# Three entries of a row gathered to its own partition instead of five, and two shared chunks a tile instead of one

## The edit

J falls from 5 to 3, so 13 of the 16 ranks can go to shared places; each tile has CH = 2 chunks of 128 places, and `pick`, `pickT`, `got`, `slot` and what follows them are made for E = 8 chunks a group instead of 4. A group has 12 own and 8 shared gathers instead of 20 and 4. The four comparisons that made `pickT` are one instruction over all chunks. On GpSimd, `rstds(g + 2)` stands ahead of a group's gathers instead of between its second and third tile. The copy `hid` is gone: ScalarE's tanh reads psW itself, and TensorE waits for that tanh before it writes psW anew. Parts in which only a name or a view changes are left out.

```diff
@@ -33,8 +33,10 @@
     RANKS = 16
-    J = 5
+    J = 3
     X = RANKS - J
+    CH = 2
+    E = R * CH
     EXPBITS = 0x7F800000
@@ -66,13 +68,13 @@
         colcode = sb("colcode", [1, CELL], f16)
-        onesrow = sb("onesrow", [1, P])
         onesf = sb("onesf", [P, P])
+        onesrow = onesf[0:1, :]
         meanw = sb("meanw", [P, 1])
-        colno = sb("colno", [P, P], f16)
+        colno = sb("colno", [P, CH * P], f16)
         rowno = sb("rowno", [P, P], f16)
         colid = sb("colid", [P, 1])
-        negslot = sb("negslot", [P, X])
+        negslot = sb("negslot", [P, CH, X])
         nowhere = sb("nowhere", [P, RANKS])
@@ -93,7 +95,8 @@
         NTB = 3
-        tab = [sb(f"tab{b}", [P, R, TW]) for b in range(NTB)]
+        taball = sb("taball", [P, NTB, R, TW])
+        tab = [taball[:, b] for b in range(NTB)]
         vmean = sb("vmean", [1, TW])
...
@@ -131,37 +133,38 @@
         ends = sb("ends", [P, NT])
-        passed = sb("passed", [P, R, P], f16)
-        pick = [sb(f"pick{b}", [P, R, P]) for b in range(2)]
-        vsum = pick[1]
-        pickT = [sb("pickT0", [P, R, P]), tab[1][:].rearrange("p r w -> p (r w)")[:, 0:R * P].rearrange("p (r w) -> p r w", r=R)]
-        got = sb("got", [P, R, PKW])
-        slot = sb("slot", [P, R, X])
-        slotx = sb("slotx", [P, R, X])
-        xsum = sb("xsum", [P, R])
-        xindex = sb("xindex", [P, R], u32)
+        passed = sb("passed", [P, R, CH * P], f16)
+        pick = [sb(f"pick{b}", [P, R, CH * P]) for b in range(2)]
+        vsum = pick[1][:, :, 0:DO]
+        pickT = [sb("pickT0", [P, E, P])[:],
+                 taball[:].rearrange("p b r w -> p (b r w)")[:, R * TW:R * TW + E * P].rearrange("p (e w) -> p e w", e=E)]
+        got = sb("got", [P, E, PKW])
+        slot = sb("slot", [P, E, X])
+        slotx = sb("slotx", [P, E, X])
+        xsum = sb("xsum", [P, E])
+        xindex = sb("xindex", [P, E], u32)
 
         NCB = 3
-        colsall = sb("colsall", [P, NCB, R, J + 1, TW])
+        colsall = sb("colsall", [P, NCB, R, J + CH, TW])
         cols = [colsall[:, b] for b in range(NCB)]
         staged = colsall[:].rearrange("p b r j w -> p (b r j w)")[:, 0:NT * D].rearrange("p (t d) -> p t d", d=D)
-        prod = tab[0][:].rearrange("p r w -> p (r w)")[:, 0:R * J * H].rearrange("p (r j h) -> p r j h", r=R, j=J)
-        prodx = sb("prodx", [P, R, H])
+        prod = tab[0].rearrange("p r w -> p (r w)")[:, 0:R * J * H].rearrange("p (r j h) -> p r j h", r=R, j=J)
+        prodx = sb("prodx", [P, E, H])
         rawscore = sb("rawscore", [P, R, J])
-        xscore = sb("xscore", [P, R])
-        spread = sb("spread", [P, R, X])
+        xscore = sb("xscore", [P, E])
+        spread = sb("spread", [P, E, X])
         score = sb("score", [P, R, RANKS])
         leak = sb("leak", [P, R, RANKS])
-        masked_s = sb("masked_s", [P, R, RANKS])
+        masked_s = leak
         smax = sb("smax", [P, R])
         pnorm = sb("pnorm", [P, R, RANKS])
-        backx = sb("backx", [P, R, X])
-        xprob = sb("xprob", [P, R])
+        backx = sb("backx", [P, E, X])
+        xprob = sb("xprob", [P, E])
 
@@ -198,14 +201,14 @@
         psQ = psT[1][:, 0:R * (H + 1)]
-        psStart = psE[:, 256:256 + R]
-        psPick = psE[:, 0:R * PKW].rearrange("p (r w) -> p r w", r=R)
+        psStart = psE[:, 376:376 + R]
+        psPick = psE[:, 0:E * PKW].rearrange("p (e w) -> p e w", e=E)
         psSpread = psO[:, 0:R * X].rearrange("p (r w) -> p r w", r=R)
-        psBack = psO[:, 64:64 + R * X].rearrange("p (r w) -> p r w", r=R)
+        psBack = psO[:, 64:64 + E * X].rearrange("p (e w) -> p e w", e=E)
         psMix = psO[:].rearrange("p (r w) -> p r w", r=R)
         psMean = psE[0:1, 384:384 + DO]
-        psCheck = psE[:, 300:301]
-        psPrep = psE[:, 320:320 + 2 * H + 1]
+        psCheck = psE[:, 380:381]
+        psPrep = psE[:, 300:300 + 2 * H + 1]
         dbank = [psS[0][:], psS[1][:], psT[0][:], psT[1][:], psO[:], psW[:, 0:512]]
...
@@ -440,25 +442,25 @@
                 b = g % NCB
+                if g + 2 < G:
+                    rstds(g + 2)
                 pool.wait_ge(index_ready, g + 1)
                 for r in range(R):
-                    if r == 2 and g + 2 < G:
-                        rstds(g + 2)
                     for j in range(J):
                 pool.wait_ge(xindex_ready, g + 1)
-                for r in range(R):
-                    nc.gpsimd.indirect_dma_start(cols[b][:, r, J, :], None, table[:, :],
-                                                 bass.IndirectOffsetOnAxis(ap=xindex[:, r:r + 1], axis=0),
+                for e in range(E):
+                    nc.gpsimd.indirect_dma_start(cols[b][:, e // CH, J + e % CH, :], None, table[:, :],
+                                                 bass.IndirectOffsetOnAxis(ap=xindex[:, e:e + 1], axis=0),
                                                  bounds_check=bound, oob_is_err=False).then_inc(xgathered[b], 16)
             select(ident[:], ALU.not_equal, 1.0, 0)
-            fill(vsum[:], 0.0)
+            fill(vsum, 0.0)
             fill(identb[:], 0.0)
@@ -466,17 +468,17 @@
             count_up(colcode[:], CELL, 0)
-            count_up(colno[:], P, 0)
+            count_up(colno[:], CH * P, 0)
             count_up(rowno[:], P, 1)
             count_up(colid[:], 1, 0, 1)
-            count_up(negslot[:], X, 0, 0, -1)
+            nc.gpsimd.iota(negslot[:], pattern=[[P, CH], [-1, X]], base=0, channel_multiplier=0,
+                           allow_small_or_imprecise_dtypes=True).then_inc(consts_ready, 1)
             pool.wait_ge(filled, nfilled[0])
             nc.gpsimd.memset(ones16[:], 1.0).then_inc(consts_ready, 1)
-            nc.gpsimd.memset(onesrow[:], 1.0).then_inc(consts_ready, 1)
             nc.gpsimd.memset(spare[:, NT * D:], 0.0).then_inc(consts_ready, 1)
@@ -518,8 +520,7 @@
                 if u > G:
-                    pe.wait_ge(left_ready, u - G)
-                    pe.wait_ge(hid_ready, u - G)
+                    pe.wait_ge(tanh_x, u - G)
 
...
@@ -592,23 +593,28 @@
                 pe.wait_ge(q_ready, g + 1)
-                for r in range(R):
-                    last = nc.tensor.matmul(psPick[:, r, :], pick[g % 2][:, r, :], pk[:, R * g + r, 0:PKW], start=True, stop=True)
+                for e in range(E):
+                    r, c = e // CH, e % CH
+                    last = nc.tensor.matmul(psPick[:, e, :], pick[g % 2][:, r, c * P:(c + 1) * P], pk[:, R * g + r, 0:PKW],
+                                            start=True, stop=True)
                 last.then_inc(picked, 1)
                 pe.wait_ge(spread_ready, g + 1)
-                pe.wait_ge(pickT_ready, R * (g + 1))
+                pe.wait_ge(pickT_ready, g + 1)
                 if g > 0:
                     pe.wait_ge(result_ready, g)
-                for r in range(R):
-                    last = nc.tensor.matmul(psSpread[:, r, :], pickT[g % 2][:, r, :], spread[:, r, :], start=True, stop=True)
+                for e in range(E):
+                    last = nc.tensor.matmul(psSpread[:, e // CH, :], pickT[g % 2][:, e, :], spread[:, e, :],
+                                            start=e % CH == 0, stop=e % CH == CH - 1)
                 last.then_inc(spread_made, 1)
                 pe.wait_ge(pnorm_ready, g + 1)
-                for r in range(R):
-                    last = nc.tensor.matmul(psBack[:, r, :], pick[g % 2][:, r, :], pnorm[:, r, J:RANKS], start=True, stop=True)
+                for e in range(E):
+                    r, c = e // CH, e % CH
+                    last = nc.tensor.matmul(psBack[:, e, :], pick[g % 2][:, r, c * P:(c + 1) * P], pnorm[:, r, J:RANKS],
+                                            start=True, stop=True)
                 last.then_inc(back_made, 1)
@@ -618,9 +624,10 @@
                 pe.wait_ge(xweighted, g + 1)
-                for r in range(R):
-                    last = nc.tensor.matmul(psMix[:, r, :], pickT[g % 2][:, r, :], cols[b][:, r, J, 0:DO],
-                                            start=False, stop=r == R - 1)
+                for e in range(E):
+                    r, c = e // CH, e % CH
+                    last = nc.tensor.matmul(psMix[:, r, :], pickT[g % 2][:, e, :], cols[b][:, r, J + c, 0:DO],
+                                            start=False, stop=e == E - 1)
                 last.then_inc(mixed, 1)
...
@@ -766,10 +773,11 @@
             def tanh_hid(g):
-                act.wait_ge(hid_ready, g + 1)
+                act.wait_ge(left_ready, g + 1)
                 if g > 0:
                     act.wait_ge(tx_turned, g)
-                nc.scalar.activation(tx[:], hid[:].rearrange("p r h -> p (r h)"), ACT.Tanh).then_inc(tanh_x, 1)
+                nc.scalar.activation(tx[:].rearrange("p (a c h) -> p a c h", a=2, c=2), psW_v[:, :, :, DO:TW],
+                                     ACT.Tanh).then_inc(tanh_x, 1)
 
...
@@ -886,7 +894,6 @@
                 dve.wait_ge(h_ready, R * (g + 1))
```

(41 more changed lines are left out.)

## The program it belongs to

```python
def reference(x, adj, neigh, Wx1, bx1, Wx2, bx2, Wn1, bn1, Wn2, bn2, Wv, bv, Wfx, bfx):
    h = jnp.maximum(_layernorm(x, axis=-1), 0.0)                 # x: 4096 x 256
    neib_att = jnp.tanh(neigh @ Wn1 + bn1) @ Wn2 + bn2           # 4096 x 32
    value = neigh @ Wv + bv                                      # 4096 x 128
    x_att = jnp.tanh(h @ Wx1 + bx1) @ Wx2 + bx2                  # 4096 x 32
    ws = jnp.einsum('nh,mh->nm', x_att, neib_att)                # 4096 x 4096
    ws = jax.nn.leaky_relu(ws, negative_slope=0.01)
    ws = jnp.where(adj > 0, ws, jnp.float32(-9000000000000000.0))
    ws = jax.nn.softmax(ws, axis=1)
    return x + jnp.concatenate([h @ Wfx + bfx, ws @ value], axis=1)
```

## Baseline

| | |
|---|---|
| time, median of 3 runs | 376.23 us (375.21 to 378.01) |
| the profiled execution | 376.43 us, span 374.4 us |
| TensorE (matmul) | 274.3 us busy, 73% |
| GpSimd (POOL) | 237.1 us busy, 63% |
| VectorE (DVE) | 207.8 us busy, 56% |
| ScalarE (ACT) | 151.1 us busy, 40% |
| mean granted TensorE clock | 0.769 of full speed |
| chain that ended last | GpSimd 51%, issue 18%, TensorE 15%, VectorE 6%, DMA 5%, ScalarE 2% |
| own gathers, L450 | 160, mean 1109 ns, 177.4 us busy, idle before them 68.5 us |
| shared gathers, L455 | 32, mean 1014 ns, 32.4 us busy, idle before them 14.3 us |
| weighing of a group's own rows, L1041, VectorE | 8, mean 2825 ns |
| mixing of own rows, L619, TensorE | 80 matmul passes, mean 669 ns |

### Its profile

How to read it: one execution, slowest core, us unless ns; L and a number is a source line. 1 busy time by engine, 2 the same in 40 slices (tenths; PEclk the granted TensorE clock), 3 DMA queues, 4 the chain that set the end, 5 groups by cost and what they waited for, 6 DMA issues and landing times.

```text
span 374.4 us, 3914 instructions
## 1 busy us (share of the span) xinstructions
PE 274.3 (73%) x1121; PEld 168.8 (45%) x1136; DVE 207.8 (56%) x830; ACT 151.1 (40%) x146; POOL 237.1 (63%) x242
## 2 busy tenths in 40 slices
PE   2987845859959797889989799995999950670263
PEld 1975612526426344544644474464446520630142
DVE  0364615314773993596569737944966881930250
ACT  2125862089762782265459406740674000000000
POOL 7142320687357877887788778778877877877300
PEclk9999976559968799557969855996579995585558
DMA  6999999249999799569957991998343122122001
GB/s 212 410 416 427 408 436 430 88 147 423 415 415 421 256 400 380 218 218 349 357 193 288 393 380 45 334 381 352 121 178 94 32 65 74 40 74 70 15 0 61
DMA packets 20031, 93.74 MB, mean 250 GB/s; under 512 B 6358, under 2 KB 9578, under 8 KB 15910
## 3 DMA queue, kind: packets, MB, share of 16 engines
q1 hardware_dynamic: 8724, 77.94, 52.0%
q0 software_dynamic: 9216, 10.71, 10.3%
q10 hardware_dynamic: 2066, 4.80, 3.4%
HBM read 91.64 MB, written 6.82 MB: 263 GB/s over the span
## 4 chain that ended last, share of the span: by engine, by line
POOL 51%; issue 18%; PE 15%; DVE 6%; DMA 5%; ACT 2%; POOLq 0%; SPq 0%; ACTq 0%
POOL colsall L450 41%; POOL colsall L455 7%; PE psS L576 3%; PE psW L531 3%; PE psW L544 2%; DMA table<-tab 2%; DMA colsall<-L_gnn_neigh 2%; PE psO L619 2%; POOL rstd L439 1%; PE psW L542 1%; PE psT L506 1%; ACT bitsall L742 1%; DVE tab L866 1%; DVE colsall L1041 1%; DMA colsall<-table,xindex 1%
## 5 line engine op out<-in xcount | busy, mean ns | idle before, releaser
L450 POOL DMA_INDIRECT colsall<-table,index x160 | 177.4, 1109 | 68.5 <-issue 47.5
L742 ACT ACTIVATE bitsall<-adjt 128x4096 bf16<-128x4096 int32 x32 | 115.4, 3607 | 5.2 <-DMA adjt<-adj 4.0
L576 PE MATMUL psS<-bitsall,bitdiag 128*128 128x512 bf16 x241 | 81.1, 491 | 3.0 <-issue 3.0
L576 PEld LDWEIGHTS psS<-bitsall,bitdiag 128*128 128x128 bf16 x256 | 27.4, 117 | 46.7 <-issue 34.7
L619 PE MATMUL psO<-colsall,ident 128*128 128x512 f32 x80 | 41.3, 669 | 2.4 <-DVE backx L1047 2.4
L455 POOL DMA_INDIRECT colsall<-table,xindex x32 | 32.4, 1014 | 14.3 <-issue 9.5
L765 ACT ACTIVATE hgrp<-xall,shift,rstd 128x256 f32<-128x256 f32 x32 | 16.6, 589 | 57.6 <-DVE shift L883 57.0
L904 DVE MAX8 cand<-psS 128x8 f32<-128x128 f32 x128 | 28.2, 283 | 12.5 <-PE psS L576 12.5
L544 PE MATMUL psW<-wide_wx,rowsT 128*128 128x160 f32 x128 | 30.9, 372 | 0.0
L433 POOL TENSOR_TENSOR pick<-pick,tab 128x512 f32<-128x512 f32 x8 | 10.2, 1275 | 28.3 <-DVE tab L866 28.3
L782 ACT ACTIVATE prob<-masked_s 128x64 f32<-128x64 f32 x8 | 2.0, 246 | 63.5 <-DVE masked_s L1025 63.5
(11 more groups left out here) (136 smaller groups left out, 372.4 us busy)
## 6 DMA issues: line engine op xcount, KB each, us to landing
adjt<-adj SPq DMA_DIRECT2D x32, 2048.0 KB, 11.8
xall<-x SPq DMA_DIRECT2D x8, 512.0 KB, 15.6
out<-xall SPq DMA_DIRECT2D x8, 512.0 KB, 5.4
table<-tab ACTq DMA_DIRECT2D x8, 320.0 KB, 10.1
colsall<-table,index POOLq DMA_INDIRECT x160
colsall<-L_gnn_neigh ACTq DMA_DIRECT2D x4, 512.0 KB, 10.4
colsall<-L_gnn_neigh SPq DMA_DIRECT2D x4, 512.0 KB, 11.3
colsall<-table,xindex POOLq DMA_INDIRECT x32, 7.8
```

The lines of the kernel that those rows point to most:

```text
L450: nc.gpsimd.indirect_dma_start(cols[b][:, r, j, :], None, table[:, :], bass.IndirectOffsetOnAxis(ap=index[g % 2][:, r, j:j + 1], axis=0), ...
L576: last = nc.tensor.matmul(psS[b][:], bitdiag[:, k, :], bits[c][:, k * CELL:(k + 1) * CELL], start=False, stop=k == NK - 1)
L742: nc.scalar.activation(bits[t % NB], adjt[t % NA][:], ACT.Relu, accum_out=adjsum[:, t:t + 1]).then_inc(adj_read, 1)
```

## On the chip

Run time went up by 3.4%.

| | before | after |
|---|---|---|
| time, median | 375.72 us (374.26 to 378.01, 4 runs) | 388.88 us (386.49 to 391.38, 4 runs) |
| span of the profiled execution | 374.4 us | 388.1 us |

The ratio is 1.0345 with a 95% interval of 1.0256 to 1.0434: the kernel became slower. Some executions of a kernel run at a lower mean granted clock and take over 1.5% longer than its fastest; ratios and intervals leave them out.

The account below looks back on a forecast made before the run. GpSimd's gathers bound the kernel, its saving mostly eaten by a second loop: five steps of 34 us, then 30 and 28, start the last shared gather near 339 us, 10 us earlier, tail level; 363 us, range 345 to 382.

Parts of the forecast that it names:

- a second loop: From a group's last shared gather through rows landing, spread, pick, softmax and back to the next xindex; 24.2 us before the change.
- 24 us for the loop: Last shared gather to next xindex: 24.2 us becomes about 27, say 24; with 10.4 us of shared gathers, period 34 to 37.
- less where the clock is high: The loop to the next xindex would be shorter than about 27 us at a high TensorE clock, say 24 us.
- the five steps: The first five of seven steps between groups' shared gathers, taken at 34 us each, against 35.1 before.
- its way to the other side: TensorE stays at its low clock, every step takes 37 us, time 382 us; slower by over 1% given 0.17.
- the wait for rstd: Wait before the softmax in the loop, which the change would remove, shortening the loop by 2.6 us.
- The last steps: The last two of seven steps between groups, taken at 30 and 28 us because their loop has no search.
- the predicted 339: Start of the last shared gather, expected near 339 us, 10 us earlier than before.
- The tail behind it: What follows the last shared gather, expected level: less mixing and weighing, more small matmuls.
- The saving of 36 us by GpSimd alone: Four fewer gathers a group at 1.3 us save 5.2 us; seven such steps would bring about 36 us.
- its 4 us more a group: TensorE, already 86% busy, gains about 4 us of work a group, pointing to a slower kernel.

## Review

### Why the prediction was wrong

**The mechanism was named, its size was not.** The prediction said that GpSimd's saving would be eaten by a second loop: a group's shared gathers land, its scores go through TensorE and VectorE, and only behind that comes the next group's index of the shared places. This is the main cause of the measured outcome. In the changed kernel GpSimd waits 64.9 us for that index (4.8 us before), and the step between groups rose from 35.1 to 37.4 us although GpSimd has 5.2 us less to issue in it. With the index made ahead of the scores, and all work kept, that wait went down from 50.0 to 2.5 us between 110 and 360 us in the trace, and the median fell from 388.9 to 372.1 us.

**The term that failed: 24 us for the loop.** The prediction worked out about 27 us from the end of the shared gathers to the next index, and then took 24, "less where the clock is high". Measured in five turns: 27.7, 25.5, 26.8, 26.2 and 26.0 us. The eight gathers behind it took 11.3 us instead of 10.4, as the first one now costs 1.73 us in place of 1.00 and starts 0.4 us after the index. So the five steps took 36.8 to 38.9 us, 37.7 on average and not 34, which is 19 us in all. The prediction had this case as its way to the other side: TensorE at its low clock, 37 us a step, 382 us. By its own sum that time is five steps of 37 us with the last two left as they were.

**That about 27 us came out so nearly right is in part luck.** The working added 5.6 us for twice the passes of spread, pick and back, and took off the wait for rstd. In the turn from 262.65 us, the shared rows landed 1.7 us sooner than in the turn that it started from (6.8 us behind the last gather, 8.5 before), and a term that it did not have took the place: a search on TensorE stands between pick and back, and with twice the passes ahead of it, it kept back waiting for 4.05 us after the probabilities were there.

**Why the high clock did not help.** The 16 spread passes took 3.59 us in the seven groups where TensorE had just waited for VectorE, 2.7 us or more, and 1.85 us in the one where it had not:

```profile
271.04 3.59 PE L608 MATMUL psO<-spread,pickT 128*128 128x13 f32 x16 [2.69 <-DVE spread L1017]
...
308.59 1.85 PE L608 MATMUL psO<-spread,taball 128*128 128x13 f32 x16
```

Windows of the changed kernel (busy time by engine, then PEclk, the granted clock as a share of full speed):

```profile
271.00:275.00 4.00, 3.96 (x19) 3.96 (x19) 3.03 (x14) 1.20 (x3) 3.24 (x3) 0.50 0.94 373
...
310.00:311.00 1.00, 1.00 (x11) 1.00 (x11) 0.45 (x3) 0.00 (x0) 0.70 (x2) 1.00 0.28 73
311.00:312.00 1.00, 1.00 (x8) 1.00 (x7) 0.93 (x5) 0.24 (x1) 0.89 (x1) 0.51 0.28 78
```

TensorE waits for the gathered rows, and the matmuls that come right after, spread and pick, run at the lower of its two levels, 1.2 GHz and not 2.4 (granted clock 0.50 from 271 to 275 us). The mean granted clock, 0.77 in both kernels, does not show this. The Trainium skill, on its page "TensorE: Matmul & The Clock Gate", section "HAM oscillation — how this bites in real kernels", describes a matmul stage that drops to the lower clock at each wait for data; the spread rows agree. A wait is not the whole story, though: in the group without one the 16 pick passes behind spread took 2.98 us, between the 1.88 and 3.63 us of the two levels: the clock fell from 1.00 to 0.51 at 311 us, while TensorE was busy all the time. What made it fall there is open.

**The last steps were counted wrongly.** The prediction gave the last two steps no search and 30 and 28 us. The step from group 5 to group 6 still holds the search for group 7: it took 34.0 us. Only the last had none, with 28.8 us. That is 5 us more. Together with the 19 us it puts the last shared gather at 361.1 us and not at the predicted 339. The tail behind it, called level, was 1.6 us longer. The rest of the 26 us between 363 and 388.9, some 2 to 3 us, is in the forecast itself: a last gather 10 us earlier and a level tail give 366 us, not 363.

**The saving of 36 us by GpSimd alone** did not come even without the loop. With the loop cut the time was 372.1 us, 4 us below the kernel before. GpSimd then waited for the own index, from search and rank, and the chain that ended last ran 67% on TensorE. With the pick moved ahead of the wide matmuls too, TensorE was busy 37.6 of 40 us and the time was 388.0 us; with half of the small matmuls in that kernel it was 357 to 373 us. So TensorE's work, in the order of its program, is the second limit, close behind the loop. The prediction had mentioned its 4 us more a group and given it no time of its own.

**TensorE's added work alone was not the cause.** With the small matmuls made twice in the kernel before, TensorE was busy 302.6 us, more than in the changed kernel (295.4), and the time was 380.5 us with a step of 35.1 us. In the changed kernel the same passes stand in a loop that nothing covers: with half of them, and the second chunk's entries left out, it took 358.1 us, its step 32.7 us.

**Which part of the change costs.** Three own entries with one chunk a tile, and what does not fit left out, took 321.0 us in one execution, with a step of 29.5 us. So 12 own gathers are cover enough there; the second chunk, needed to hold what they leave over, costs 68 us: four more gathers a group on GpSimd, twice the passes of spread, pick and back, and wider work on VectorE. The runs do not divide the 68 us among these, but for the passes: halving them in the changed kernel brought 31 us.

How much more than 17 us the cut would bring with a better order on TensorE stays open; one other order made it worse.

### What to carry to other kernels

When the busiest engine gets less to do, look for the loop that it was covering: follow one group's data round to the same point of the next group, add it up at the clock that its own instructions had in the trace, and compare it with the step, not with the engine's busy time. Walk round it in the order of each engine's program too, as work that the loop doesn't need can stand in its way. Matmuls that directly follow a wait for data belong at the lower clock in such a sum unless the trace shows otherwise; here the spread passes were slow in all seven groups in which they followed one. Work in a loop that nothing covers costs nearly its full length in each turn, whatever the engine's share of busy time (5.3 us of passes taken out made the step 4.7 us shorter); the same work where there is cover may cost almost nothing (28 us more of TensorE in the kernel before cost 4.5 us).

### What the runs showed of the hardware

- A float32 matmul pass with 128x128 weights took the same time with 13 columns as with 47: 16 passes took 3.59 and 3.63 us at the lower clock, some 225 ns each, and 1.85 and 1.88 us, some 117 ns each, at the higher. With 128 columns 16 passes took 1.95 us. The weight loads beside the 3.59 us were busy for 3.49 us of it.
- After a wait of only 2.14 us, with the pick moved ahead of the wide matmuls, the 16 pick passes took 2.69 us and the wide matmuls behind them 1.44 us for four, against 0.81 without that wait; this lasted for more than 7 us. That the clock is lower behind a wait is no rule, though. In the kernel before, passes ran at the higher level behind a wait of 2.01 us, eight in 1.06 us, and seven search matmuls ahead of that wait had taken 3.18 us, at the lower level:

```profile
119.73 3.18 PE L576 MATMUL psS<-bitsall,bitdiag 128*128 128x512 bf16 x7 [0.33 <-issue]
...
124.93 1.06 PE L611 MATMUL psO<-pnorm,pick 128*128 128x11 f32 x8 [2.01 <-DVE pnorm L1034]
```

- In the changed kernel the first indirect gather that GpSimd issued after it had waited for the shared index took 1.73 us, the ones behind it mostly 1.00. It is not the wait alone: with one chunk a tile the first took 1.19 us, and in the kernel before, after a wait of 4.80 us, 1.00. Why is open.
